# Two more score banks, AV on the banks of wo and FFN, and a new order of the units in each step

## The chip, the cores and the metric

The kernel runs on the 8 cores of one Trainium2 chip, the same program on each. Each core takes 2 of the 16 sequences; nothing is exchanged. The metric is the device time of the slowest core in microseconds. A profile is one execution, taken on the slowest core (core 2 here).

## The reference

`x` is (16, 2048, 1024), float32. The layer is attention with a sliding window of 256, residual, layer norm, a complex-valued linear layer, residual, layer norm.

```python
q = (x @ Wq + bq)      # 16 heads of 64;  k, v: 2 heads of 64
scores = q . k over the window (128 keys before, 127 after), zero-padded at the ends
out = softmax(scores) @ v;  attn = out @ Wo + bo
x = layernorm(x + attn)
real = xr @ WR.T - xi @ WI.T + b_r;  imag = xr @ WI.T + xi @ WR.T + b_i
x = layernorm(x + concat(real, imag))   # WR, WI: 512 x 512, unfolded from two small factors
```

## The kernel before, in words

One function, `schedule(E)`, is run once for each engine, and emits only that engine's instructions; the waits are on semaphores counted in it. So each engine has one queue, in the order in which the units are called, and the order of the calls is the schedule. It is written out by hand.

For each of the two batches (sequences of 2048), `emit_qkv(b, q)` computes the projections of 512 rows at a time: loads of x from GpSimd's queue, cast on ACT, transposes on TensorE through the one bank `pT`, and matmuls into `pW[0]`, `pW[1]` and `pB`. Blocks 0 and 1 come first, block 2 after step k = 5, block 3 after k = 9. In batch 0 `emit_wbuild` unfolds the FFN weights once.

Then 19 steps, k = 0 to 18, work on 128 rows each as a pipeline: scores of tile S = k, AV, wo and the first layer norm of tile P = k - 1, statistics of Q2 = k - 2, FFN and second layer norm of Q3 = k - 3. Its units:

- `sc_unit(b, S, c, pair)`: two matmuls (L534), heads of two quads, for the key block c (0 left, 1 own, 2 right); three blocks by two pairs make six score pairs in a step. They write `pS[0]` and `pS[1]`, and wait for `scb0` and `scb1`, that is for the exponentials of the pair before.
- `exp_unit`: two exponentials on ACT (L552) into EX. `mask_unit`: for c = 0 and 2, two multiplications on GpSimd (L568).
- `av_unit(b, P, quad)`: 12 small matmuls (L591) into `pS[2]` or `pS[3]`, which wait for `avb0` or `avb1`. `recip_unit` (L609) and `normts_unit` (four L619) read them on DVE and normalise.
- `attnT_unit`: eight transposes (L641) into `pT`, a copy on DVE (L649). `wo_unit(b, P, half)`: eight matmuls (L666) and the bias (L670) into `pW[half]`.
- `ln1_unit`: two additions that read `pW` (L714), the sum of squares (L679, in `lnstats`, which ln2out uses too), four tiny operations (L682 to L689). `rstd1_unit`: logarithm and exponential on ACT (L733, L738), three tiny ones on DVE (L745 to L751).
- `statT_unit(b, Q2)`: two transposes (L763, L765) of the row statistics into `pT` and a copy (L771). `x1t_unit(b, Q3)`: eight transposes (L788) into `pT` and a copy to x1T (L795).
- `ffn_unit(b, Q3, half)`: eight matmuls (L818) and two rows (L822, L825) into `pW[half]`; it waits for x1T.
- `ln2out_unit(b, Q3)`: two additions that read `pW` (L841), the sum of squares (L679), seven tiny operations, logarithm and exponential on ACT (L868, L873), r2c (L880), the output tile (L887), and the store of y, issued by GpSimd (L895) behind a wait for L887.

The five compute queues see the units of a step in the order that the diff shows on its removed side: in short, sc 1, x1t, AV 0, sc 2, AV 1, statT, ffn 0, recip and normts 0 and 1, sc 3, AV 2, ffn 1, sc 4, AV 3, recip and normts 2 and 3, attnT, sc 5, ln2out, wo 0, sc 6, wo 1, ln1, rstd1.

Of the kernel before, what the change touches and what calls it, by code (L numbers as in the profile page):

```python
# [9 lines left out]
AF = mybir.ActivationFunctionType  # L10
# [8 lines left out]
def build_nc(debug=False):  # L19
# [79 lines left out]
    expbias = sb("expbias", [128, 1], F32)  # L99
# [19 lines left out]
    pS = [nc.alloc_psum_tensor(f"pS{i}", [128, 512], F32).ap() for i in range(4)]  # L119
    pW = [nc.alloc_psum_tensor(f"pW{i}", [128, 512], F32).ap() for i in range(2)]  # L120
# [38 lines left out]
    def ap3(base_ap, offset, dims):  # L159
        return AP(base_ap.tensor, offset, dims)  # L160

    def schedule(E):
        cur = E.cur
        ten = E.h if cur == "t" else None
# [5 lines left out]
        if cur == "v":  # L170
# [4 lines left out]
            i = vec.memset(VB[:], 0.0)  # L175
# [5 lines left out]
            i = vec.memset(KT[:, 2176:2304], 0.0)  # L181
# [328 lines left out]
        def sc_unit(b, S, c, pair):  # L510
            parity = (S // 4) % 2
            kb = S - 1 + c
            qready = E.res(f"QT{parity}")["r"]
            kready = E.res(f"KT{S // 4}")["r"]
            knext = E.res(f"KT{min(S // 4 + 1, 3)}")["r"]
            i = None
            for gq in range(2):
                quad = pair * 2 + gq
                rowbase = 64 * gq
                tilegrp = pair * 2048  # L520
                if cur == "t":
                    if gq == 0:
                        if b == 0 and S == 0 and c == 0:
                            E.wait(ev_init_v)
                        if debug and b == 0 and S in (1, 2) and c == 0 and pair == 0:
                            E.wait(E.ev.get("dbg0"))
                        E.wait(qready)
                        E.wait(kready)
                        E.wait(knext)
                    E.wait(E.res(f"scb{quad % 2}")["f"])  # L530
                rhs = ap3(QT, rowbase * 8192 + parity * 4096 + tilegrp
                          + (S % 4) * 128, [[8192, 64], [512, 4], [1, 128]])
                lhsT = KT[rowbase:rowbase + 64, (kb + 1) * 128:(kb + 2) * 128]
                i = ten.matmul(pS[quad % 2][:, :], lhsT, rhs, start=True, stop=True,  # L534
                               tile_position=(rowbase, 0)) if cur == "t" else None
            ev_sc = E.inc("t", i if cur == "t" else None)
            E.ev[f"sc_{S % 2}_{c}_{pair}"] = ev_sc
            if S % 4 == 3 and c == 2 and pair == 1:
                E.res(f"QT{parity}")["f"] = ev_sc

        def exp_unit(b, S, c, pair):
            ev_sc = E.ev[f"sc_{S % 2}_{c}_{pair}"]
            for gq in range(2):
                quad = pair * 2 + gq
                exi = (S % 2) * 12 + c * 4 + quad
                rex = E.res(f"exfree{exi}")
                if cur == "s":
                    if b == 0 and S == 0 and c == 0 and pair == 0 and gq == 0:
                        sca.wait_ge(SEMH["v"], ev_init_v[1])
                    E.wait(ev_sc)  # L550
                    E.wait(rex["f"])
                    i = sca.activation(EX[:, exi * 512:(exi + 1) * 512],  # L552
                                       pS[quad % 2][:, :], AF.Exp, bias=expbias[:])
                ev_e = E.inc("s", i if cur == "s" else None)
                E.ev[f"exp_{S % 2}_{c}_{quad}"] = ev_e
                if gq == 1:
                    E.res(f"scb0")["f"] = E.ev[f"exp_{S % 2}_{c}_{pair * 2}"]
# [14 lines left out]

        def av_unit(b, S, quad):
            g = quad % 2
            bank = 2 + quad % 2
            vready = E.res(f"VB{S // 4}")["r"]
            vnext = E.res(f"VB{min(S // 4 + 1, 3)}")["r"]
            if cur == "t":
                E.wait(E.res(f"avb{quad % 2}")["f"])
                E.wait(vready)  # L580
                E.wait(vnext)
                for c in range(3):
                    key = ("msk" if c != 1 else "exp") + f"_{S % 2}_{c}_{quad}"
                    E.wait(E.ev[key])
            first = True
            i = None
            for c in range(3):
                kb = S - 1 + c
                exi = (S % 2) * 12 + c * 4 + quad
                for hh in range(4):  # L590
                    i = ten.matmul(  # L591
                        pS[bank][:, hh * 65:(hh + 1) * 65],
                        EX[:, exi * 512 + hh * 128: exi * 512 + (hh + 1) * 128],
                        VB[:, (kb + 1) * 130 + g * 65: (kb + 1) * 130 + (g + 1) * 65],
                        start=first, stop=(c == 2 and hh == 3)) if cur == "t" else None
                    first = False
            ev = E.inc("t", i if cur == "t" else None)
            E.ev[f"av_{S % 2}_{quad}"] = ev
            for c in range(3):
                E.res(f"exfree{(S % 2) * 12 + c * 4 + quad}")["f"] = ev  # L600

        def recip_unit(b, S, quad):
            ring = S % 2
            i = None
            if cur == "v":
                E.wait(E.ev[f"av_{S % 2}_{quad}"])
                if quad == 0:
                    E.wait(E.res(f"attn{ring}")["f"])
                i = vec.reciprocal(Rrec[:, ring * 16 + quad * 4: ring * 16 + (quad + 1) * 4],  # L609
                                   ap3(pS[2 + quad % 2], 64, [[512, 128], [65, 4]]))  # L610
            E.inc("v", i)

        def normts_unit(b, S, quad):
            ring = S % 2
            bank = 2 + quad % 2
            E.bar("v")
            i = None
            for hh in range(4):
                i = vec.tensor_scalar(  # L619
                    attn[:, ring * 1024 + quadcol[quad] + hh * 64:  # L620
                         ring * 1024 + quadcol[quad] + (hh + 1) * 64],
                    ap3(pS[bank], hh * 65, [[512, 128], [1, 64]]),
                    Rrec[:, ring * 16 + quad * 4 + hh: ring * 16 + quad * 4 + hh + 1],
                    None, ALU.mult) if cur == "v" else None
            ev_nq = E.inc("v", i)
            E.res(f"avb{quad % 2}")["f"] = ev_nq
            if quad == 3:
                E.res(f"attn{ring}")["r"] = ev_nq
                E.ev[f"nq_{ring}"] = ev_nq
# [270 lines left out]
        for b in range(NB):  # L900
# [12 lines left out]
            for k in range(19):  # L913
# [3 lines left out]
                    exp_unit(b, S, 0, 0)  # L917
                if 0 <= Q3 < 16:
                    x1t_unit(b, Q3)
                if 0 <= P < 16:  # L920
                    av_unit(b, P, 0)
                if S < 16:
                    sc_unit(b, S, 0, 1)
                    exp_unit(b, S, 0, 1)
                    mask_unit(b, S, 0, 0)
                    mask_unit(b, S, 0, 1)
                if 0 <= P < 16:
                    av_unit(b, P, 1)
                if 0 <= Q2 < 16:
                    statT_unit(b, Q2)  # L930
                if 0 <= Q3 < 16:
                    ffn_unit(b, Q3, 0)
                if 0 <= P < 16:
                    recip_unit(b, P, 0)
                    recip_unit(b, P, 1)
                    normts_unit(b, P, 0)
                    normts_unit(b, P, 1)
                if S < 16:
                    sc_unit(b, S, 1, 0)
                    exp_unit(b, S, 1, 0)  # L940
# [130 lines left out]
```

How the kernel before makes its waits and increments, by code:

```python
        def bar(self, name):  # L143
            if self.cur == name:
                self.h.wait_ge(SEMH[name], self.c[name])
# [1 line left out]
        def wait(self, ev):  # L147
            if ev is None:
                return
            if isinstance(ev, list):
                for e in ev:
                    self.wait(e)
                return
            self.h.wait_ge(SEMH[ev[0]], ev[1])
# [7 lines left out]
    def schedule(E):  # L162
# [4 lines left out]
        gps = E.h if cur == "g" else None  # L167
        syn = E.h if cur == "sync" else None
        if cur == "v":
            vec.memset(expbias[:], -32.0)
            vec.memset(neghalf[:], -0.5)
            vec.memset(ones_row[:], 1.0)
            vec.memset(ones_col[:], 1.0)
            i = vec.memset(VB[:], 0.0)
            i.then_inc(SEMH["v"], 1)
            vec.wait_ge(SEMH["v"], E.c["v"] + 1)
            vec.memset(ap3(VB, 64, [[2340, 128], [130, 18]]), 1.0)
            vec.memset(ap3(VB, 129, [[2340, 128], [130, 18]]), 1.0)
            vec.memset(KT[:, 0:128], 0.0)
# [22 lines left out]
        E.inc("db", i, 16)  # L203
        i = syn.dma_start(brow_st[0:1, :], bo_d.rearrange("(o f) -> o f", o=1)) \
            if cur == "sync" else None
        ev_bo = E.inc("db", i, 16)
        if cur == "s":
            sca.wait_ge(SEMH["db"], ev_bo[1])
            i = sca.copy(bo_row[:], brow_st[:])
        ev_borow = E.inc("s", i if cur == "s" else None)
        if cur == "sync":
            syn.wait_ge(SEMH["s"], ev_borow[1])
        i = syn.dma_start(brow_st[0:1, 0:512], br_d.rearrange("(o f) -> o f", o=1)) \
```

## Time and profile before

| what | us |
|---|---|
| median of the runs (2 runs, 1473.8 to 1477.1) | 1475.5 |
| the profiled execution | 1476.7 |
| its span, first to last instruction, slowest core | 1475.1 |
| spans of the 8 cores | 1452.2 to 1475.1 |
| TensorE matmul busy | 880.6 (60%) |
| DVE busy | 581.2 (39%) |
| ACT busy | 394.5 (27%) |
| GpSimd busy | 349.9 (24%) |

The granted clock of TensorE is a mean of 0.71 of full speed on this core; full speed is 2.4 GHz and 0.50 is 1.2 GHz. No engine is busy for the whole span, so the shares don't say what sets the time; the waits within a step have to be read. DMA engines are nearly idle in the loop (some 18 GB/s in a steady step).

### The profile page before, as it was taken

What the parts mean: (1) busy time and instruction counts of PE and PEld (TensorE: products, weight loads), DVE (VectorE), ACT (ScalarE), POOL (GpSimd) and SP (SyncE); (2) the same over time, 40 slices, a digit from 0 to 9 for tenths busy, and PEclk for the clock granted to TensorE, in tenths of its full rate; (3) what the DMA queues carried; (4) which work ended last, traced back from release to release, by engine and by line L of the source; (5) the groups of instructions that cost most, each with busy time, mean ns of one, the idle gap of its engine ahead of it and who ended that gap; (6) DMA issues with size and microseconds to landing.
All of it is one profiled execution on the core that took longest, in us unless ns stands there. A gap on an engine that the chain in (4) does not pass through costs nothing.

```text
span 1475.1 us, 17792 instructions; the slowest of 8 cores (1452.2 to 1475.1 us)
## 1 busy us (share of the span) xinstructions
PE 880.6 (60%) x4650; PEld 364.0 (25%) x4712; DVE 581.2 (39%) x1764; ACT 394.5 (27%) x675; POOL 349.9 (24%) x324
## 2 busy tenths in 40 slices
PE   0066335666576658666755576666667657576663
PEld 0032001222232223222221232222332223222221
DVE  0011442355335541665454101365154533644553
ACT  2332113332232322222210234322322223222200
POOL 0000003343223421334210104333042222432310
PEclk9997555677696668776666686677776668766677
DMA  4520000000200020000000300000100020000000
GB/s 125 178 80 1 0 1 0 1 15 16 72 1 29 15 72 1 15 30 15 15 15 29 100 29 1 1 15 28 59 16 15 15 71 1 30 15 15 15 29 29
DMA packets 15873, 44.56 MB, mean 30 GB/s; under 512 B 3091, under 2 KB 5539, under 8 KB 15782
## 3 DMA queue, kind: packets, MB, share of 16 engines
q0 software_dynamic: 9216, 33.56, 6.2%
q1 hardware_dynamic: 6566, 9.87, 2.4%
q8 instruction: 46, 0.75, 0.2%
q14 instruction: 45, 0.37, 0.1%
HBM read 26.65 MB, written 16.78 MB: 29 GB/s over the span
## 4 chain that ended last, share of the span: by engine, by line
PE 42%; DVE 25%; issue 13%; ACT 9%; DMA 7%; POOL 1%; DVEq 1%; ACTq 0%; SPq 0%; POOLq 0%
PE pW L818 12%; PE pW L440 9%; DVE scr L679 8%; PE pS L534 5%; ACT EX L552 4%; DMA xs<-x 4%; DVE attn L619 4%; PE pS L591 3%; PE pW L666 3%; DVE pre L841 2%; PE pT L641 2%; DVE pre1b L714 2%; PE pW L822 2%; DMA xs<-wq 1%; PE pW L825 1%
## 5 line engine op out<-in xcount | busy, mean ns | idle before, releaser
L552 ACT ACTIVATE EX<-pS,expbias 128x512 bf16<-128x512 f32 x384 | 242.1, 681 | 358.0 <-PE pS L534 357.9
L568 POOL TENSOR_TENSOR EX<-EX,maskr_s 128x512 bf16<-128x512 bf16 x128 | 170.3, 1354 | 350.7 <-ACT EX L552 350.1
L568 POOL TENSOR_TENSOR EX<-EX,maskl_s 128x512 bf16<-128x512 bf16 x128 | 143.4, 1151 | 397.0 <-ACT EX L552 396.7
L534 PE MATMUL pS<-QT,KT 64*128 64x512 bf16 x384 | 121.2, 489 | 139.5 <-ACT EX L552 137.9
L666 PE MATMUL pW<-wo_sb,attnT 128*128 128x512 bf16 x480 | 160.1, 492 | 45.9 <-ACT EX L552 41.9
L440 PE MATMUL pW<-XT,wq_sb 128*128 128x512 bf16 x512 | 129.4, 420 | 9.0 <-DVE XT L420 9.0
L410 PE MATMUL pT<-identb,x_tm 128*128 128x128 bf16 x256 | 32.4, 306 | 156.1 <-ACT x_tm L400 140.8
L619 DVE TENSOR_SCALAR attn<-pS,Rrec 128x64 bf16<-128x64 f32 x512 | 110.1, 278 | 14.4 <-DVE attn L619 0.5
L609 DVE RECIPROCAL Rrec<-pS 128x4 f32<-128x4 f32 x128 | 19.9, 172 | 225.6 <-PE pS L591 225.1
L818 PE MATMUL pW<-wrt,x1T 128*128 128x512 bf16 x226 | 88.4, 525 | 22.7 <-DVE x1T L795 13.3
L679 DVE SCALAR_TENSOR_TENSOR scr<-pre1b 128x1024 bf16<-128x1024 bf16 x32 | 90.7, 2835 | 3.3
L591 PE MATMUL pS<-VB,EX 128*128 128x65 bf16 x1536 | 85.3, 216 | 7.0 <-ACT EX L552 2.9
L666 PEld LDWEIGHTS pW<-wo_sb,attnT 128*128 128x128 bf16 x512 | 55.5, 118 | 133.3 <-issue 111.3
L499 DVE COPY VB<-pT 128x128 bf16<-128x128 bf16 x32 | 7.3, 228 | 191.9 <-PE pT L493 191.9
L591 PEld LDWEIGHTS pS<-VB,EX 128*128 128x128 bf16 x1536 | 69.8, 112 | 46.2 <-issue 44.6
L641 PE MATMUL pT<-identb,attn 128*128 128x128 bf16 x256 | 31.4, 299 | 80.0 <-DVE attn L619 80.0
L534 PEld LDWEIGHTS pS<-QT,KT 64*128 64x128 bf16 x384 | 24.9, 97 | 218.1 <-issue 216.9
L420 DVE COPY XT<-pT 128x1024 bf16<-128x1024 bf16 x32 | 22.1, 691 | 134.2 <-PE pT L410 134.2
L449 ACT ACTIVATE QT<-pW,bq_sb 128x512 bf16<-128x512 f32 x64 | 44.0, 687 | 112.9 <-PE pW L440 112.9
L440 PEld LDWEIGHTS pW<-XT,wq_sb 128*128 128x128 bf16 x512 | 53.7, 106 | 83.0 <-issue 34.6
L895 POOL DMA_DIRECT2D y<-outst x32 | 18.9, 591 | 210.8 <-DVE outst L887 203.4
L410 PEld LDWEIGHTS pT<-identb,x_tm 128*128 128x128 bf16 x256 | 24.8, 138 | 163.5 <-issue 163.5
(104 smaller groups left out, 936.5 us busy)
## 6 DMA issues: line engine op xcount, KB each, us to landing
xs<-x POOLq DMA_DIRECT2D x32, 512.0 KB, 4.3
y<-outst POOLq DMA_DIRECT2D x32, 512.0 KB, 3.0
wstage<-wq SPq DMA_DIRECT2D x4, 512.0 KB, 4.2
xs<-wq SPq DMA_DIRECT2D x4, 512.0 KB, 4.5
wstage<-wo SPq DMA_DIRECT2D x4, 512.0 KB, 4.1
xs<-wo SPq DMA_DIRECT2D x4, 512.0 KB, 4.1
wstage<-wk SPq DMA_DIRECT2D x1, 512.0 KB, 4.6
xs<-wv SPq DMA_DIRECT2D x1, 512.0 KB, 4.2
```

The source lines that it names most:

```text
L410: i = ten.transpose(pT[:, c * 128:(c + 1) * 128], x_tm[:, slot * D + c * 128: slot * D + (c + 1) * 128], identb[:]) if cur == "t" else None
L440: i = ten.matmul(pW[bank][:, :], wq_sb[:, c * 1024 + t * 128: c * 1024 + (t + 1) * 128], rhsXT(c), start=(c == 0), stop=(c == 7)) \
L449: i = sca.add(QT[:, parity * 4096 + t * 512: parity * 4096 + (t + 1) * 512], pW[bank][:, :], bq_sb[:, t:t + 1])
L534: i = ten.matmul(pS[quad % 2][:, :], lhsT, rhs, start=True, stop=True, tile_position=(rowbase, 0)) if cur == "t" else None
L552: i = sca.activation(EX[:, exi * 512:(exi + 1) * 512], pS[quad % 2][:, :], AF.Exp, bias=expbias[:])
L568: i = gps.tensor_mul(EX[:, exi * 512:(exi + 1) * 512], EX[:, exi * 512:(exi + 1) * 512], m[:]) \
L591: i = ten.matmul(pS[bank][:, hh * 65:(hh + 1) * 65], EX[:, exi * 512 + hh * 128: exi * 512 + (hh + 1) * 128], VB[:, (kb + 1) * 130 + g * 6 ...
L619: i = vec.tensor_scalar(attn[:, ring * 1024 + quadcol[quad] + hh * 64: ring * 1024 + quadcol[quad] + (hh + 1) * 64], ap3(pS[bank], hh * 65 ...
L641: i = ten.transpose(pT[:, c * 128:(c + 1) * 128], attn[:, ring * 1024 + c * 128: ring * 1024 + (c + 1) * 128], identb[:]) if cur == "t" el ...
L666: ten.matmul(pW[half][:, :], attnT[:, ring * 1024 + c * 128: ring * 1024 + (c + 1) * 128], wo_sb[:, c * 1024 + half * 512: c * 1024 + (hal ...
L679: lambda: vec.scalar_tensor_tensor(scr[:], pre_getter(), 1.0, pre_getter(), ALU.mult, ALU.mult, accum_out=stt[:, c0 + 2:c0 + 3]),
L818: ten.matmul(pW[half][:, :], x1T[:, ring * 1024 + c * 128: ring * 1024 + (c + 1) * 128], wsrc[:, wc * 512:(wc + 1) * 512], start=(c == 0), ...
```

## The change

`scb` becomes four resources, one for each quad, and scores use `pS[0]` to `pS[3]`. `av_unit`, `recip_unit` and `normts_unit` use `pW[quad % 2]` in place of `pS[2 + quad % 2]`, under the resource of `pW`, which projections, wo and FFN use too. The units of a step come in another order: FFN and ln2out early, AV in two groups behind ln2out, statT behind attnT.

```diff
-                    E.wait(E.res(f"scb{quad % 2}")["f"])
+                    E.wait(E.res(f"scb{quad}")["f"])
-                i = ten.matmul(pS[quad % 2][:, :], lhsT, rhs, start=True, stop=True,
+                i = ten.matmul(pS[quad][:, :], lhsT, rhs, start=True, stop=True,
...
-                if gq == 1:
-                    E.res(f"scb0")["f"] = E.ev[f"exp_{S % 2}_{c}_{pair * 2}"]
-                    E.res(f"scb1")["f"] = ev_e
+                E.res(f"scb{quad}")["f"] = ev_e
...
-            bank = 2 + quad % 2
+            pbank = pW[quad % 2]
-                E.wait(E.res(f"avb{quad % 2}")["f"])
+                E.wait(E.res(f"pW{quad % 2}")["f"])
...
-            E.res(f"avb{quad % 2}")["f"] = ev_nq
+            E.res(f"pW{quad % 2}")["f"] = ev_nq
...
                     exp_unit(b, S, 0, 0)
                 if 0 <= Q3 < 16:
                     x1t_unit(b, Q3)
-                if 0 <= P < 16:
-                    av_unit(b, P, 0)
+                    ffn_unit(b, Q3, 0)
                 if S < 16:
                     sc_unit(b, S, 0, 1)
                     exp_unit(b, S, 0, 1)
+                if 0 <= Q3 < 16:
+                    ffn_unit(b, Q3, 1)
+                if S < 16:
                     mask_unit(b, S, 0, 0)
                     mask_unit(b, S, 0, 1)
+                if 0 <= Q3 < 16:
+                    ln2out_unit(b, Q3)
+                if S < 16:
+                    sc_unit(b, S, 1, 0)
+                    exp_unit(b, S, 1, 0)
                 if 0 <= P < 16:
+                    av_unit(b, P, 0)
                     av_unit(b, P, 1)
-                if 0 <= Q2 < 16:
-                    statT_unit(b, Q2)
-                if 0 <= Q3 < 16:
-                    ffn_unit(b, Q3, 0)
+                if S < 16:
+                    sc_unit(b, S, 1, 1)
+                    exp_unit(b, S, 1, 1)
                 if 0 <= P < 16:
                     recip_unit(b, P, 0)
                     recip_unit(b, P, 1)
                     normts_unit(b, P, 0)
                     normts_unit(b, P, 1)
+                    av_unit(b, P, 2)
+                    av_unit(b, P, 3)
                 if S < 16:
-                    sc_unit(b, S, 1, 0)
-                    exp_unit(b, S, 1, 0)
+                    sc_unit(b, S, 2, 0)
+                    exp_unit(b, S, 2, 0)
+                    mask_unit(b, S, 2, 0)
                 if 0 <= P < 16:
-                    av_unit(b, P, 2)
-                if 0 <= Q3 < 16:
-                    ffn_unit(b, Q3, 1)
-                if S < 16:
-                    sc_unit(b, S, 1, 1)
-                    exp_unit(b, S, 1, 1)
-                if 0 <= P < 16:
-                    av_unit(b, P, 3)
                     recip_unit(b, P, 2)
                     recip_unit(b, P, 3)
                     normts_unit(b, P, 2)
                     normts_unit(b, P, 3)
                     attnT_unit(b, P)
-                if S < 16:
-                    sc_unit(b, S, 2, 0)
-                    exp_unit(b, S, 2, 0)
-                    mask_unit(b, S, 2, 0)
-                if 0 <= Q3 < 16:
-                    ln2out_unit(b, Q3)
+                if 0 <= Q2 < 16:
+                    statT_unit(b, Q2)
                 if 0 <= P < 16:
                     wo_unit(b, P, 0)
```

## Rows read from the trace of the kernel before

**Rows 1.** Timeline: L733 of batch 0 k = 2, and of batch 1 k = 15.

Columns of a timeline: start in us, length in us, engine, line, operation, output and inputs, shape, count of instructions merged into the row; in brackets the idle time of the engine before it, and what ended it.

```profile
299.52 0.20 ACT L733 ACTIVATE st<-st 128x1 f32<-128x1 f32 x1 [4.14 <-DVE st L689]
...
1410.88 0.20 ACT L733 ACTIVATE st<-st 128x1 f32<-128x1 f32 x1 [5.84 <-DVE st L689]
```

**Rows 2.** Timeline: the passage from one steady step to the next, batch 0.

```profile
688.01 0.39 PE L670 MATMUL pW<-bo_row,ones_row 1*128 1x512 bf16 x1
...
688.86 0.69 DVE L714 SCALAR_TENSOR_TENSOR pre1b<-pW,x_tm 128x512 bf16<-128x512 f32 x1
688.89 0.60 POOL L895 DMA_DIRECT2D y<-outst  x1 [3.56 <-DVE outst L887]
...
689.51 2.27 POOL L568 TENSOR_TENSOR EX<-EX,maskr_s 128x512 bf16<-128x512 bf16 x2
689.66 3.21 DVE L679 SCALAR_TENSOR_TENSOR scr<-pre1b 128x1024 bf16<-128x1024 bf16 x1
...
694.08 0.20 ACT L733 ACTIVATE st<-st 128x1 f32<-128x1 f32 x1 [5.84 <-DVE st L689]
...
695.34 0.69 DVE L795 COPY x1T<-pT 128x1024 bf16<-128x1024 bf16 x1
...
695.39 1.16 PE L534 MATMUL pS<-QT,KT 64*128 64x512 bf16 x2 [5.57 <-ACT EX L552]
```

**Rows 3.** Timeline: the rest of the same step.

```profile
697.43 0.31 PE L765 MATMUL pT<-identb,spair 128*1 128x128 bf16 x1
...
702.16 0.61 PE L534 MATMUL pS<-QT,KT 64*128 64x512 bf16 x2
702.70 0.84 PE L591 MATMUL pS<-VB,EX 128*128 128x65 bf16 x12
...
703.35 1.90 PE L818 MATMUL pW<-wit,x1T 128*128 128x512 bf16 x4
...
706.92 0.39 PE L534 MATMUL pS<-QT,KT 64*128 64x512 bf16 x2
707.25 0.54 PE L591 MATMUL pS<-VB,EX 128*128 128x65 bf16 x12
...
707.90 0.18 DVE L609 RECIPROCAL Rrec<-pS 128x4 f32<-128x4 f32 x1 [4.06 <-PE pS L591]
708.19 1.83 DVE L619 TENSOR_SCALAR attn<-pS,Rrec 128x64 bf16<-128x64 f32 x8
710.27 1.01 PE L641 MATMUL pT<-identb,attn 128*128 128x128 bf16 x8 [2.48 <-DVE attn L619]
...
711.46 0.69 DVE L649 COPY attnT<-pT 128x1024 bf16<-128x1024 bf16 x1 [1.44 <-PE pT L641]
...
713.28 3.05 PE L666 MATMUL pW<-wo_sb,attnT 128*128 128x512 bf16 x7 [1.46 <-ACT EX L552]
...
718.74 0.39 PE L670 MATMUL pW<-bo_row,ones_row 1*128 1x512 bf16 x1
```

**Rows 4.** Busy time by stretch: the 10 us after that step's long gap.

Columns: stretch, its length, busy us (and instructions) of PE, PEld, DVE, ACT, POOL, granted clock, DMA share, GB/s.

```profile
695.40:705.40 10.00, 9.60 (x44) 3.60 (x46) 2.99 (x13) 2.96 (x5) 4.47 (x4) 0.50 0.01 2
```

**Rows 5.** Timeline: single operations in other steps (FFN, k = 17, k = 0, k = 1).

```profile
615.40 1.02 PE L818 MATMUL pW<-wit,x1T 128*128 128x512 bf16 x4
...
794.55 0.69 DVE L841 SCALAR_TENSOR_TENSOR pre<-pW,pre1b 128x512 f32<-128x512 f32 x1 [3.79 <-PE pW L825]
...
800.33 0.68 DVE L795 COPY x1T<-pT 128x1024 bf16<-128x1024 bf16 x1
...
892.57 1.27 ACT L552 ACTIVATE EX<-pS,expbias 128x512 bf16<-128x512 f32 x2 [0.88 <-PE pS L534]
...
921.89 1.23 DVE L679 SCALAR_TENSOR_TENSOR scr<-pre1b 128x1024 bf16<-128x1024 bf16 x1
```

More of the change, by code:

```diff
@@ L552, in exp_unit @@
                     i = sca.activation(EX[:, exi * 512:(exi + 1) * 512],
-                                       pS[quad % 2][:, :], AF.Exp, bias=expbias[:])
+                                       pS[quad][:, :], AF.Exp, bias=expbias[:])
                 ev_e = E.inc("s", i if cur == "s" else None)
                 E.ev[f"exp_{S % 2}_{c}_{quad}"] = ev_e
-                if gq == 1:
-                    E.res(f"scb0")["f"] = E.ev[f"exp_{S % 2}_{c}_{pair * 2}"]
-                    E.res(f"scb1")["f"] = ev_e
+                E.res(f"scb{quad}")["f"] = ev_e
         def mask_unit(b, S, c, pair):
@@ L591, in av_unit @@
                     i = ten.matmul(
-                        pS[bank][:, hh * 65:(hh + 1) * 65],
+                        pbank[:, hh * 65:(hh + 1) * 65],
                         EX[:, exi * 512 + hh * 128: exi * 512 + (hh + 1) * 128],
@@ L609, in recip_unit @@
                 i = vec.reciprocal(Rrec[:, ring * 16 + quad * 4: ring * 16 + (quad + 1) * 4],
-                                   ap3(pS[2 + quad % 2], 64, [[512, 128], [65, 4]]))
+                                   ap3(pW[quad % 2], 64, [[512, 128], [65, 4]]))
             E.inc("v", i)
@@ L614, in normts_unit @@
             ring = S % 2
-            bank = 2 + quad % 2
             E.bar("v")
@@ L621, in normts_unit @@
                          ring * 1024 + quadcol[quad] + (hh + 1) * 64],
-                    ap3(pS[bank], hh * 65, [[512, 128], [1, 64]]),
+                    ap3(pW[quad % 2], hh * 65, [[512, 128], [1, 64]]),
                     Rrec[:, ring * 16 + quad * 4 + hh: ring * 16 + quad * 4 + hh + 1],
```

## The prediction

> **What bounds the kernel now.** I read four views: the groups of instructions by line, the timeline of one steady step, a table of busy time by stretch, and the start times of one landmark instruction in every step. The landmark is the logarithm of the first layer norm on ACT (L733).
>
> The landmark shows that the loop is periodic. Between the first and last rows of [rows 1], and leaving out the four gaps that hold a block of projections, the gaps of full steps (k = 3 to 15, without k = 6 and 10) are 22, from 27.5 to 31.1 us; their sum is 655.2 us, so 29.8 us each. Fifteen of the 22 are between 30.6 and 31.1 us, so I work on such a step.
>
> In that step TensorE finishes the second half of wo at 688.40 (688.01 + 0.39, [rows 2]). The same point one step on is 719.13 ([rows 3]): 30.73 us. The reader is to see three things.
> - TensorE waits 5.57 us before the second score pair (L534, [rows 2]). What it waits for is a chain: the last L714, L679 (3.21 us), four tiny DVE operations, L733 and L738 on ACT, and only then the exponential, which stands behind them on ACT. From wo's end to that pair: 695.39 - 688.40 = 6.99 us. It is not only a matter of banks; the serial layer norm sets it.
> - From there to the fourth AV group (707.25) TensorE is nearly gapless for 11.86 us, first at 1.2 GHz: granted clock 0.50 over 10 us after the gap ([rows 4]). All ten matmuls of an FFN half then take about 4.5 us (702.16 - 697.43, less 0.2 for the second transpose of statistics); at 2.4 GHz four take 1.02 us ([rows 5]), so ten take 2.4.
> - The second layer norm (ln2out) runs on DVE while TensorE computes wo. It costs TensorE only the 1.39 us between the attnT copy (711.46) and wo's first matmul (712.85: its record is missing, the seven left begin one 0.43 us later at 713.28).
>
> **The change part by part.**
>
> *Four score banks.* They remove the wait of a score pair on the exponential of the pair before. In the steady step that wait coincides with the layer-norm chain, so what it is worth depends on what now stands ahead of the second pair. In the order after, this is ffn 0. It needs x1T, and the copy that makes it (L795) stands behind the same chain on DVE, at 695.34. That is later than the exponential. So TensorE still idles, a little longer relative to the chain. In k = 0 and 1 there is no FFN: the exponentials now follow each other without the 0.88 us that stands before each pair ([rows 5]). With seven to eight pairs before wo, that is about 6 us per batch, -12 us in all. Nothing else hides there: ACT has nothing to do but these.
>
> *The y DMA in GpSimd's queue.* This one helps. The issue of y (L895) stood ahead of the masks of the last pair, and waited for ln2out, so these masks started at 689.51 and L679, which began at 689.66, took 3.21 us ([rows 2]). Where nothing delays the masks, as in a step without ln2out, the same L679 takes 1.23 us ([rows 5]). With ln2out early, the y issue is long over when these masks come; they start after the first exponential, about 1.3 us before wo's end, take 2.26 us, and end at about +0.9 us, where L679 begins. I take 1.23. The other bound is 3.21. The Trainium skill, page "SBUF — State Buffer", section "SBUF: two separate sides", has these two engines exclude each other for a whole instruction, while the row could also be read as slowing; the end of the masks (691.78) plus 1.23 is 693.0, and L679 ended at 692.87. The sum is 34.0 by a free port, 36.0 by a taken one.
>
> *AV moves onto pW.* AV, wo and FFN now pass through the same two banks in turn. AV 0 can't start before ln2out's L841 has read FFN half 0, nor AV 2 before normts has read AV 0. Before, AV had its own banks.
>
> *ln2out moves ahead of recip and normts on DVE.* This is the costly edit. Behind ln2out on DVE now stand recip 0 and 1, normts 0 and 1; AV 2 and 3 wait for these. ACT queues behind it too (the two tiny functions stand ahead of exp of the third pair), but its 1.25 us pair ends before normts does. ln2out's cover was wo (some 6 us of TensorE); its new cover is score pair 3, AV 0, AV 1 and score pair 4, under 3 us. The length comes from [rows 5]: in k = 17 the last L841 begins at 794.55 and DVE is free for the next copy at 800.33, 5.78 us with no masks beside it. In the new order masks of pairs 1 and 2 end about when L841 half 1 starts, so I take this and not the 0.5 us more of the steady step.
>
> *statT moves behind attnT.* Both use the one pT bank, so its two transposes wait for attnT's copy, and wo stands behind them: 0.3 us. Its result is first used in the next step.
>
> **The sum of one new step**, from wo's end to wo's end:
> 1. wo's end to ffn 0: 0.12 to L714, 0.80 to L679 (688.86 to 689.66), 1.23, then 2.47 to the x1T copy (692.87 to 695.34), 0.69 copy, 0.12: 5.4.
> 2. ffn 0 after that idle, at 1.2 GHz: 4.5.
> 3. Score pair 2: 702.70 - 702.16 = 0.5.
> 4. ffn 1: 706.92 - 703.35 = 3.6, as now (part of it at each clock).
> 5. To AV 2: 0.12, ln2out 5.78, two reciprocals 0.35 (one is 0.29), normts 0 0.92 (half of 1.83), 0.12: 7.3.
> 6. AV 3 waits for normts 1, 0.92, then 708.19 - 707.25 = 0.94, a little more at 1.2 GHz: 2.0.
> 7. normts 2 and 3 to attnT: 710.27 - 708.19 = 2.1.
> 8. attnT 1.19, copy 0.69, 0.12, statT 0.3: 2.3.
> 9. wo 0, score pair, wo 1 in the same order as now: 719.13 - 712.85 = 6.3.
>
> Together 34.0 us. (By part: item 1 saves 1.6, items 2 to 5 with the first 0.92 of item 6 replace 11.86 by 16.8, item 8 saves 0.3, the rest is clock.) Against the mean of 29.8 that is +4.2, times 22: +92. In the four steps after projections item 1 doesn't count in either kernel; 16.8 - 11.9 - 0.3 is +4.7 each, +19. In k = 16 the score pairs are missing: +3.5 each, +7. In k = 18, x1t has to wait for statT's copy on pT: +1 per batch, +2. The start gives -12. Sum +108. The profiled execution took 1476.7 us (span 1475.1), 1.2 above the median of the runs. 1476.7 + 108 = **1585 us**.
>
> **Rivals.**
>
> *A. L679 stays at 3.21* (masks still beside it). For it: the margin is only some 0.1 us. Against: wo 1 at 1.2 GHz gives the masks still more time. 26 steps by 2.0: +52, 1637 us. Chance 0.12.
>
> *B. TensorE stays at 1.2 GHz.* New idle stretches of about 4.5, 5 and 2 us per step; the row after such an idle shows 0.50 for 10 us ([rows 4]). ffn 1 then is 4.5 (+0.9), wo with its pair 18 x 0.43 + 0.5 = 8.3 (+2.0), AV +0.2: 37.1 per step. 28 steps by 3.1: +87, 1672 us. Against it: wo 1 runs fast today after smaller gaps. Chance 0.10. The Trainium skill, page "TensorE: Matmul & The Clock Gate", section "Why this matters for your kernels", asks for no idle gaps between bursts of matmuls, since a gap brings back the half clock; by that rule alone B would be the forecast, and [rows 4] agree for the 10 us after the gap, not for wo 1.
>
> *C. TensorE at 2.4 GHz in all FFN and wo*, since the FFN halves are now nearly together. Items 2, 3, 4, 8, 9 become 2.4, 0.3, 2.4, 2.0, 4.6 (2.15 + 0.3 + 2.15, from 9 x 0.24) and 6 loses 0.1: 28.4. 22 by -1.4 is -31, with +12, -2, -12 for the rest: 1444 us, not slower. It decides only if the clock rises at once after the idle, against [rows 4]. With half of that effect the time is 1515. Chance 0.05.
>
> *D. The bank wait was the real limit.* TensorE's 5.57 us are put down to ACT's exponential. If ffn 0 were ready by then, they would go: 22 x (29.8 - 25.2) and the start, about 1360 us. The Trainium skill, page "Perfetto Trace Analysis", section "Optimization Strategy", reads a gap that repeats as a possible lack of PSUM. The order on DVE speaks against it: L795 starts at 695.34, after L679 and L733. Chance 0.04.
>
> **How the numbers follow.** The forecast has 0.69; its own range, from half of the overlaps and of the clock terms, is 1550 to 1620. For 8 in 10 I leave out B, C and D (0.19) and take in A: **1535 to 1655 us**. Faster than before by over 2% (about what a measurement of this kernel tells from no change): D and half of C, 0.06. Within 2%: the other half of C and what no case names, 0.05. Slower: 0.89.
>
> **What would show it.** In the profile after: a period of about 34 us between the L733; ffn 0 waiting for L795; DVE going from L887 straight into L609, and AV 2 waiting for L619, some 5 us idle; L679 from pre1b at about 1.2 us; the masks of the last pair starting without L895 before them; k = 0 shorter. Wrong would be: AV 2 without a wait, L679 at 3 us, or a granted clock far from 0.65 to 0.7.

## The result

| kernel | median of its runs, us | ratio to before (95% interval) |
|---|---|---|
| before | 1474.1 (10 runs) | 1 |
| after | 1643.1 (11 runs) | 1.115 (1.112 to 1.118) |

The change makes the kernel 169 us slower. The forecast was 1585 us in a range of 1535 to 1655: the sign and the mechanism were right, and the loss was taken at 108 us, 61 too little (the time itself 58 too low, since the forecast started from one execution of 1476.7 us). In the experiments below every ratio is to the kernel before as it ran in the same round (medians of 1475 to 1481 us).

The landmark of [rows 1], the logarithm of the first layer norm (L730 in this kernel), gives the gaps of the same 22 full steps: 32.6 to 37.2 us, 35.6 on average, where before had 29.8 and the forecast 34.0. The steady step beside [rows 2, 3] is below, from the timeline of the kernel after (core 0). First from wo's end (723.24 + 0.39 = 723.63) to the FFN:

```profile
723.24 0.39 PE L667 MATMUL pW<-bo_row,ones_row 1*128 1x512 bf16 x1
...
723.80 0.69 DVE L711 SCALAR_TENSOR_TENSOR pre1b<-pW,x_tm 128x512 bf16<-128x512 f32 x1 [2.14 <-PE pW L667]
...
724.61 1.23 DVE L676 SCALAR_TENSOR_TENSOR scr<-pre1b 128x1024 bf16<-128x1024 bf16 x1
...
727.04 0.20 ACT L730 ACTIVATE st<-st 128x1 f32<-128x1 f32 x1 [4.36 <-DVE st L686]
...
728.30 0.69 DVE L792 COPY x1T<-pT 128x1024 bf16<-128x1024 bf16 x1
...
729.35 1.87 PE L815 MATMUL pW<-wrt,x1T 128*128 128x512 bf16 x4 [4.85 <-DVE x1T L792]
```

The first FFN matmul waits 4.85 us for the copy of x1T, which comes at the end of the layer-norm chain on DVE. The sum of squares (L676 here, L679 before) takes 1.23 us and no longer 3.21. Then the middle of the step, where the new wait is:

```profile
738.85 0.61 PE L534 MATMUL pS<-QT,KT 64*128 64x512 bf16 x2
739.03 0.69 DVE L838 SCALAR_TENSOR_TENSOR pre<-pW,pre1b 128x512 f32<-128x512 f32 x1 [4.33 <-PE pW L822]
...
744.81 0.24 DVE L607 RECIPROCAL Rrec<-pW 128x4 f32<-128x4 f32 x2
745.16 1.83 DVE L616 TENSOR_SCALAR attn<-pW,Rrec 128x64 bf16<-128x64 f32 x8
...
746.72 1.76 PE L589 MATMUL pW<-VB,EX 128*128 128x65 bf16 x24 [4.92 <-DVE attn L616]
```

DVE is inside ln2out from 739.03 (its last L838) to 744.81, 5.78 us, to the hundredth what [rows 5] gave; the reciprocals and normts follow, and TensorE idles 4.92 us before AV 2. Over the whole run, the groups by line show it on the AV matmuls (busy us, mean ns, then idle time of the engine before them and who ended it). The first fence is before, the second after:

```profile
L591 PE MATMUL pS<-VB,EX 128*128 128x65 bf16 x1536 | 85.3, 216 | 7.0 <-ACT EX L552 2.9 <-POOL EX L568 1.5
```

```profile
L589 PE MATMUL pW<-VB,EX 128*128 128x65 bf16 x1536 | 90.1, 223 | 180.5 <-DVE attn L616 150.1 <-DVE pre L838 14.6 <-POOL EX L566 5.8
L815 PE MATMUL pW<-wrt,x1T 128*128 128x512 bf16 x256 | 111.5, 585 | 136.0 <-DVE x1T L792 136.0
L676 DVE SCALAR_TENSOR_TENSOR scr<-pre1b 128x1024 bf16<-128x1024 bf16 x32 | 39.2, 1225 | 3.3
```

AV's idle went from 7 to 181 us, the FFN's is 136 us. The wait of the score matmuls on ACT (same view, L534), 138 us before, is 10.5 now, and the time came back at the next two places. Last, busy time by stretch of that step (columns as in [rows 4]): the whole step, then from ffn 0 to score pair 3, the idle before AV 2, AV 2 to wo, and wo.

```profile
723.60:759.20 35.60, 22.55 (x119) 8.92 (x118) 14.08 (x51) 8.26 (x16) 9.45 (x10) 0.62 0.04 15
...
729.35:739.40 10.05, 10.05 (x25) 2.54 (x25) 1.07 (x3) 1.27 (x2) 3.52 (x4) 0.50 0.00 0
741.80:746.60 4.80, 0.00 (x0) 0.00 (x0) 3.20 (x16) 2.81 (x6) 0.60 (x1) 0.50 0.00 2
746.70:753.30 6.60, 3.50 (x37) 2.37 (x38) 3.06 (x13) 1.27 (x2) 2.26 (x2) 0.50 0.19 76
753.30:759.20 5.90, 5.90 (x23) 2.02 (x22) 0.98 (x3) 1.27 (x2) 1.16 (x2) 0.79 0.00 0
```

TensorE ran at 1.2 GHz (0.50) for the 10 us of FFN, busy all the time, and up to wo. Before, the same 10 us after the gap were at 0.50 too, but only the first half of the FFN and a part of the second fell into them. Over the 22 full steps the second half (ffn 1, from its first matmul to the end of its last row) took 3.2 us on average before and 3.9 after.

Where the 169 us are: 22 full steps by 5.8 is 127; the four gaps with projections are 28 longer (70 to 75 us, before 65 to 67); from the landmark of k = 15 to the last second layer norm (L865, before L868) it takes 66 us in each batch in place of 56 and 53, +22; from the first exponential of a batch to its first landmark 29.1 in place of 34.6, -11. That is 166, and so is the difference of the two profiled spans (1641.5 and 1475.1).

### The profile page after: what moved, and what is told of

It reads as the page before. It is cut to its first block, busy times and chain, and to the rows that moved or that the text cites. A ratio compares the mean times of both kernels' runs of the same rounds, so it can differ in the third digit from the quotient of the medians.

```text
span 1641.5 us, 17854 instructions; the slowest of 8 cores (1623.4 to 1641.5 us)
## 1 busy us (share of the span) xinstructions
PE 936.6 (57%) x4712; PEld 376.0 (23%) x4712; DVE 525.6 (32%) x1764; ACT 389.2 (24%) x675; POOL 325.2 (20%) x324
## 4 chain that ended last, share of the span: by engine, by line
PE 49%; DVE 24%; issue 12%; DMA 6%; ACT 6%; DVEq 1%; POOL 1%; SPq 0%; ACTq 0%; POOLq 0%
PE pW L815 13%; PE pW L663 10%; PE pW L440 8%; DVE attn L616 5%; DVE scr L676 5%; DMA xs<-x 3%; PE pW L589 3%; PE pS L534 2%; PE pT L638 2%; PE pW L819 2%; PE pW L667 1%; DVE pre L838 1%; DVE attnT L646 1%; DVE x1T L792 1%; PE pW L822 1%
## 5 line engine op out<-in xcount | busy, mean ns | idle before, releaser
L566 POOL TENSOR_TENSOR EX<-EX,maskr_s 128x512 bf16<-128x512 bf16 x128 | 144.6, 1149 | 304.3 <-ACT EX L552 304.1
L589 PE MATMUL pW<-VB,EX 128*128 128x65 bf16 x1536 | 90.1, 223 | 180.5 <-DVE attn L616 150.1
L815 PE MATMUL pW<-wrt,x1T 128*128 128x512 bf16 x256 | 111.5, 585 | 136.0 <-DVE x1T L792 136.0
L663 PE MATMUL pW<-wo_sb,attnT 128*128 128x512 bf16 x512 | 176.3, 507 | 2.4 <-DVE attnT L646 2.4
L838 DVE SCALAR_TENSOR_TENSOR pre<-pW,pre1b 128x512 f32<-128x512 f32 x64 | 44.3, 691 | 264.6 <-PE pW L822 264.6
L589 PEld LDWEIGHTS pW<-VB,EX 128*128 128x128 bf16 x1536 | 74.7, 116 | 206.9 <-issue 206.4
L410 PE MATMUL pT<-identb,x_tm 128*128 128x128 bf16 x256 | 32.3, 306 | 147.7 <-ACT x_tm L400 131.5
L616 DVE TENSOR_SCALAR attn<-pW,Rrec 128x64 bf16<-128x64 f32 x512 | 110.2, 278 | 15.1 <-DVE Rrec L607 1.4
L534 PE MATMUL pS<-QT,KT 64*128 64x512 bf16 x384 | 106.5, 490 | 11.9 <-ACT EX L552 10.5
L711 DVE SCALAR_TENSOR_TENSOR pre1b<-pW,x_tm 128x512 bf16<-128x512 f32 x64 | 44.2, 691 | 182.7 <-PE pW L667 182.7
L815 PEld LDWEIGHTS pW<-wrt,x1T 128*128 128x128 bf16 x256 | 31.6, 132 | 189.1 <-issue 185.3
L865 ACT ACTIVATE st<-st 128x1 f32<-128x1 f32 x32 | 6.5, 203 | 255.1 <-DVE st L853 255.1
```

The lines of the kernel that those rows point to most:

```text
L534: i = ten.matmul(pS[quad][:, :], lhsT, rhs, start=True, stop=True, tile_position=(rowbase, 0)) if cur == "t" else None
L566: i = gps.tensor_mul(EX[:, exi * 512:(exi + 1) * 512], EX[:, exi * 512:(exi + 1) * 512], m[:]) \
L589: i = ten.matmul(pbank[:, hh * 65:(hh + 1) * 65], EX[:, exi * 512 + hh * 128: exi * 512 + (hh + 1) * 128], VB[:, (kb + 1) * 130 + g * 65: ...
L616: i = vec.tensor_scalar(attn[:, ring * 1024 + quadcol[quad] + hh * 64: ring * 1024 + quadcol[quad] + (hh + 1) * 64], ap3(pW[quad % 2], hh ...
L663: ten.matmul(pW[half][:, :], attnT[:, ring * 1024 + c * 128: ring * 1024 + (c + 1) * 128], wo_sb[:, c * 1024 + half * 512: c * 1024 + (hal ...
L711: i = vec.scalar_tensor_tensor(pre1b[:, p3 * 1024 + half * 512: p3 * 1024 + (half + 1) * 512], pW[half][:, :], 1.0, x_tm[:, slot * D + hal ...
```

## The experiments

The theory (serial): each of two DVE chains, ln2out and ln1 with rstd1, stands ahead of work that TensorE needs next, and TensorE's order has nothing to put beside it. The rivals: AV's sharing of pW; the number of score banks; TensorE's clock.

**1. ln2out in two.** The kernel after; only the two additions of ln2out stay ahead. The rest of it (sums, ACT, output tile) goes under wo, and the issue of y behind the last masks.

```diff
+        def ln2rest_unit(b, S):
...
                 if 0 <= Q2 < 16:
                     statT_unit(b, Q2)
+                if 0 <= Q3 < 16:
+                    ln2rest_unit(b, Q3)
                 if 0 <= P < 16:
                     wo_unit(b, P, 0)
...
                     mask_unit(b, S, 2, 1)
+                if 0 <= Q3 < 16:
+                    y_unit(b, Q3)
```

> The kernel after, with ln2out cut in two: its two additions that read pW stay where they are, the rest (sum of squares, tiny operations, ACT, output tile) moves to behind attnT and statT, where wo covers it on TensorE; y is issued behind the last masks. Serial theory (ln2out stands ahead of the reciprocals and normts 0 and 1 on DVE): these then start about 3.4 us earlier in each step, the period falls from 35.6 to about 32.2 us, 28 steps give -95: about 1548 us. Rival (AV sharing pW with FFN and wo is what costs): AV still waits for the same two additions on the same banks, so about 1640 us remains.

Measured 1528.4 us, ratio 1.037 (1.034 to 1.040): 115 us came back, 95 were expected. The mean full step is 31.0 us. AV still shares pW, so sharing isn't what costs these 115 us. Nor is it the later issue of y: the sum of squares (L676 from pre1b) took 1.48 us on average here and 1.23 in the kernel after. What is left of AV's idle (75 us, by the same group) the view puts down mostly to ACT; but over the full steps AV 2 starts 0.7 us after the end of normts 0, here as in the kernel after, so it is still DVE that ends it. No run separates the 54 us that this kernel still lies above before; ffn 0 waits 151 us for x1T here, more than in the kernel after.

**2. The order after, the banks of before.**

```diff
...
-                    E.wait(E.res(f"scb{quad}")["f"])
+                    E.wait(E.res(f"scb{quad % 2}")["f"])
...
-            pbank = pW[quad % 2]
+            pbank = pS[2 + quad % 2]
```

> The order of the units as in the kernel after, with the banks of before (two score banks, AV on pS 2 and 3). Serial theory: the order alone makes the steady step, so the period stays within 0.5 us of 35.6, and only the start of each batch loses what the four score banks gave there: 1640 to 1665 us. Rival 1 (sharing pW costs): near 1500 us. Rival 2 (four score banks help in each step, hidden by the order): over 1700 us.

Measured 1656.8 us, ratio 1.123 (1.119 to 1.128). The mean full step is 35.1 us, half a microsecond less than after. So in a steady step the banks give nothing and cost at most 0.5; the order makes the step. The score matmuls wait 138 us for ACT, as before, and AV only 57 in place of 181: with two score banks TensorE meets the delay of ln2out mostly at score pair 4 (113 of the 138 us), which waits for the exponentials of pair 3, and these stand behind ln2out's functions on ACT. With four it meets the delay at AV 2. What the four score banks bring is at the start of each batch: 29.1 us to the first landmark in the kernel after, 37.2 here, 16 us in two batches.

**3. Before, y issued late.** Nothing but the place of one DMA issue on GpSimd's queue.

```diff
...
                     mask_unit(b, S, 2, 1)
+                if 0 <= Q3 < 16:
+                    y_unit(b, Q3)
```

> The kernel before, with only the issue of y moved behind the masks of the last score pair on GpSimd's queue. Port theory (L679 of the first layer norm waits for the masks, and these wait for the issue of y): L679 from pre1b falls from about 3.2 to about 1.3 us in every full step and TensorE's wait before the second score pair by as much: 24 to 26 steps by 1.9, about 1428 us. Rival (another chain ends at the same time, or the masks just come later): within 0.5% of 1474 us.

Measured 1424.7 us, ratio 0.967 (0.964 to 0.969), the mean full step 27.2. The row of the sum of squares, by the groups by line of this kernel:

```profile
L679 DVE SCALAR_TENSOR_TENSOR scr<-pre1b 128x1024 bf16<-128x1024 bf16 x32 | 53.2, 1662 | 3.3
```

It took 2.84 us on average before. The issue of y, which only waited, cost before 50 us, since it held the masks back until DVE needed the port. But the expected time was hit in part by luck: in most full steps the row fell from 3.21 to 1.88 us, not to 1.3, because these masks still end after it has begun. The wait of the score matmuls (all of L534) fell by 29 us, from 139.5 to 110.7. Another part is TensorE's clock (granted clock over 300 to 900 us: 0.716 before, 0.745 here): ffn 1 took 2.5 us on average in a full step, in place of 3.2.

**4. Before, ln2out early.** Banks and order of before, only ln2out moved ahead of reciprocals and normts 2 and 3.

```diff
...
                     av_unit(b, P, 3)
+                if 0 <= Q3 < 16:
+                    ln2out_unit(b, Q3)
+                if 0 <= P < 16:
                     recip_unit(b, P, 2)
...
-                if 0 <= Q3 < 16:
-                    ln2out_unit(b, Q3)
```

> The kernel before, its banks and its order, with only ln2out moved ahead of the reciprocals and normts 2 and 3. Serial theory: normts 2 and 3 start about 5 us later; wo no longer waits for L841 (-0.3), L714 not for L887 (-0.3), and L679 runs without masks beside it (-1.9): +2.5 us per step, 28 steps, about 1545 us. Rival (the position of ln2out is not what costs in the kernel after, the rest of the new order or the banks are): 1430 to 1475 us.

Measured 1513.8 us, ratio 1.027 (1.024 to 1.029): the sign was right, the size (expected 1545) was not. The timeline of one step:

```profile
700.12 0.59 POOL L895 DMA_DIRECT2D y<-outst  x1 [11.88 <-DVE Rrec L609]
701.91 1.01 PE L641 MATMUL pT<-identb,attn 128*128 128x128 bf16 x8 [7.90 <-DVE attn L619]
...
710.96 1.23 DVE L679 SCALAR_TENSOR_TENSOR scr<-pre1b 128x1024 bf16<-128x1024 bf16 x1
```

attnT's wait is 7.90 us, in [rows 3] it is 2.48: +5.4. y leaves before the last masks, and the sum of squares is down to 1.23. Kernel 3 has most of that gain too (1.66 on average), so the move's own price is about 4 against 3: 89 us. One reordering made the two effects together, and the visible +40 us hides a loss of twice the size.

**5. Filler matmuls.** The kernel after, 12 unused matmuls into pB before ffn 0 and before AV 2.

```diff
...
                     x1t_unit(b, Q3)
+                    fill_unit(12)
                     ffn_unit(b, Q3, 0)
...
                     normts_unit(b, P, 1)
+                    fill_unit(12)
                     av_unit(b, P, 2)
```

> The kernel after, with 12 extra matmuls of 512 columns into the idle bank pB before ffn 0 and 12 before AV 2, where TensorE idles 4.9 us each; their results are not used, nothing of the computation changes. Clock theory (what the step costs beyond my sum is the 1.2 GHz that follows each idle stretch): ffn 0 and ffn 1 fall from about 4.5 to 2.4 us each, wo 0 by about 1: the period falls by 3 to 5 us, to about 31.5; about 1525 us. Rival (the clock follows something else, or the fillers end after the waits that they cover, 12 x 0.43 is 5.2 us): 1643 us or up to 20 us more.

Measured 1584.6 us, ratio 1.073 (1.069 to 1.077): 58 us faster with 768 matmuls more, and only half of what was expected. The mean granted clock from 300 to 900 us is 0.80, in the kernel after 0.68. The timeline after a filled gap:

```profile
740.69 1.02 PE L822 MATMUL pW<-wrt,x1T 128*128 128x512 bf16 x4 [2.29 <-DVE x1T L792]
741.55 1.60 PE L822 MATMUL pW<-witn,x1T 128*128 128x512 bf16 x4
...
746.28 1.91 PE L822 MATMUL pW<-wrt,x1T 128*128 128x512 bf16 x4
```

ffn 0 starts fast (four matmuls in 1.02 us); TensorE had been busy up to 2.3 us before. Then it slows while it is busy, and ffn 1 is at 1.2 GHz (1.91). Over the full steps ffn 0 took 3.2 us (4.4 in the kernel after) and ffn 1 3.7 (3.9), where 2.4 was expected of both. So the clock is a real part of the loss: it can't be more than some of it, as kernel 1 won 115 us at a mean clock of 0.70 (after: 0.69). Why it fell within a busy stretch, these runs don't settle.

**6. The wait that ends last, last.** The kernel after; in `av_unit` one line moves behind five waits that are long over.

```diff
...
-                E.wait(E.res(f"pW{quad % 2}")["f"])
                 E.wait(vready)
                 E.wait(vnext)
                 for c in range(3):
                     ...
                     E.wait(E.ev[key])
+                E.wait(E.res(f"pW{quad % 2}")["f"])
```

> The kernel after, with the wait of AV for its bank (the one that ends last) moved behind its five other waits, which are long over. AV 2 began 0.64 us after the end of normts 0, ffn 0 (two waits behind) 0.36 us after its copy, attnT (one behind) 0.25. Theory (each satisfied wait that stands behind the last one costs TensorE's queue about 0.1 us): AV 2 starts 0.4 to 0.5 us earlier, 28 steps: about 1630 us, AV 2's idle of 4.9 becomes 4.5. Rival (the 0.64 us has another cause): within 0.2% of 1643 us.

Measured 1614.1 us, ratio 1.094 (1.089 to 1.098), 29 us faster than after, where 13 were expected. The timeline of this kernel:

```profile
735.51 1.83 DVE L616 TENSOR_SCALAR attn<-pW,Rrec 128x64 bf16<-128x64 f32 x8
...
736.51 1.79 PE L589 MATMUL pW<-VB,EX 128*128 128x65 bf16 x24 [5.31 <-DVE attn L616]
```

normts 0 ends at 736.43 (half of the 1.83), AV 2 starts 0.08 us later; in the kernel after it was 0.64 (746.08 to 746.72). That is 0.56 us for five waits, 0.11 each on average, and 16 us over 28 steps. All 22 full steps show it: from ffn 1's end to AV 2 they take 7.39 us on average in place of 7.95. The idle that L838 ends (before AV 1) fell as well, from 14.6 to 5.0 us, but AV 2 comes behind ln2out on DVE all the same, so this gave the full steps nothing. The rest goes, as far as the full steps show, with TensorE's clock: they are now a mix of 32.3 and 36 us, and the two FFN halves, otherwise unchanged, take 0.5 us less per step (4.4 and 3.8 us in the kernel after, 4.2 and 3.4 here, each to the next score pair), wo 0.2 more. Why more of the steps have the higher clock isn't shown.

**7. Before, rstd1 out of the way, and 8. with y late.** Two score banks, AV on its own banks. x1t goes between the halves of wo, rstd1 behind ffn 0 of the next step, statT behind ffn 1.

```diff
...
                     ffn_unit(b, Q3, 0)
+                if 0 <= Q2 < 16:
+                    rstd1_unit(b, Q2)
...
+                if 0 <= Q2 < 16:
+                    x1t_unit(b, Q2)
                 if 0 <= P < 16:
                     wo_unit(b, P, 1)
                     ln1_unit(b, P)
-                    rstd1_unit(b, P)
```

> The kernel before and its banks. rstd1 (its two ACT functions stand ahead of the next step's first exponential) moves to behind ffn 0 of the next step, x1t to between the two halves of wo, ahead of ln1 on DVE, and statT behind ffn 1. Theory (TensorE's 5.57 us before the second score pair is the layer-norm chain, not the score banks): with two score banks as before, that wait shrinks to some 1 us; the step falls by 4 to 6 us, 24 to 26 steps: 1340 to 1380 us. Rival (the two score banks make that wait): it stays, 1460 us or more.

> The last kernel with y issued behind the last masks as well. If the layer-norm chain is off TensorE's path there, the 1.9 us that L679 loses no longer count: within 0.7% of that kernel. If it is still on it, 20 to 45 us faster.

Kernel 7 measured 1476.1 us, ratio 1.000 (0.997 to 1.003): the expectation missed by 100 us. Kernel 8 measured 1341.2 us, ratio 0.910 (0.905 to 0.915). Neither expectation foresaw that one DMA issue would be worth 135 us. In kernel 7 the wait before the second score pair did shrink, from 5.57 to 0.52 and 0.21 us (the whole of L534 from 139.5 to 32.0), so the layer-norm chain and not the two banks had made it. But look at what came in its place, from its timeline:

```profile
670.73 2.26 POOL L568 TENSOR_TENSOR EX<-EX,maskr_s 128x512 bf16<-128x512 bf16 x2
...
671.45 0.37 PE L534 MATMUL pS<-QT,KT 64*128 64x512 bf16 x1 [0.52 <-ACT EX L552]
671.48 7.03 DVE L679 SCALAR_TENSOR_TENSOR scr<-pre1b 128x1024 bf16<-128x1024 bf16 x1
672.02 0.37 PE L534 MATMUL pS<-QT,KT 64*128 64x512 bf16 x1 [0.21 <-ACT EX L552]
...
672.96 4.46 POOL L568 TENSOR_TENSOR EX<-EX,maskl_s 128x512 bf16<-128x512 bf16 x4
...
682.90 0.82 PE L591 MATMUL pS<-VB,EX 128*128 128x65 bf16 x12 [7.07 <-DVE attn L619]
```

The exponentials now come at once, so the masks of the next step follow on those of the last pair without a break: six, from 670.73 to 677.42. The sum of squares waits for all of them and takes 7.03 us, and AV 2 waits 7.07 for normts behind it. With y's issue between the two groups of masks (kernel 8) DVE gets the port first, the row is

```profile
683.88 2.66 POOL L568 TENSOR_TENSOR EX<-EX,maskr_s 128x512 bf16<-128x512 bf16 x2 [2.47 <-ACT EX L552]
...
686.34 1.28 DVE L679 SCALAR_TENSOR_TENSOR scr<-pre1b 128x1024 bf16<-128x1024 bf16 x1
686.49 0.59 POOL L899 DMA_DIRECT2D y<-outst  x1
...
687.10 4.86 POOL L568 TENSOR_TENSOR EX<-EX,maskl_s 128x512 bf16<-128x512 bf16 x4
```

and the mean full step is 24.4 us.

**9 and 10. The sums of ln1 later too, and 10. with AV's wait last.** Before AV 2, kernel 8 still waited 2.5 us for normts.

```diff
...
                     normts_unit(b, P, 1)
+                if 0 <= Q2 < 16:
+                    ln1stats_unit(b, Q2)
...
+                if 0 <= Q2 < 16:
+                    rstd1_unit(b, Q2)
```

> The last kernel of the call before (rstd1, x1t, statT and y moved, 1341 us), with the sum of squares and the tiny operations of ln1 moved too, behind normts 0 and 1 of the next step. There AV 2 still waited 2.5 us in each step for normts, which stood behind L679 to L751 on DVE. Serial theory (what stands ahead of normts 0 and 1 on DVE is paid in full, since AV 2 waits for them): 26 steps by about 2.3, 1280 us. Rival (the masks of the next step then run beside L679, which takes 3 to 7 us, and normts 2 and 3 wait instead): 1330 us or more.

> The same, with AV's wait for its bank behind its other waits. If each wait behind the last one costs 0.11 us, as in the kernel after, but AV 2 no longer idles, nothing changes: within 0.5% of the same kernel without it. If AV still wakes after an idle: 5 to 15 us faster.

Measured 1344.1 us (0.912, 0.906 to 0.918) and 1343.1 us (0.911, 0.906 to 0.916): nothing against the 1341 of kernel 8, where 9 was expected at 1280. The wait before AV 2 is gone, but rstd1 came later with the sums, and statT, which had not waited, now waits 1.24 us for it and the next score pair and AV 3 come later too (timeline):

```profile
689.69 0.22 PE L768 MATMUL pT<-identb,spair 128*1 128x128 bf16 x1 [1.24 <-DVE spair L756]
```

The mean full step is 24.3 us, as in kernel 8 (24.4). A wait was moved, not removed. In kernel 10 AV no longer woke from an idle, and the order of its waits made no difference, as expected for that case.

**11 and 12. The kernel after, both chains out of the way.** Kernel 1, with x1t and rstd1 moved as in kernel 7 (rstd1 to behind ffn 1 here); 12 also has AV's wait last.

> The kernel after with four score banks and AV on pW, ln2out cut in two and y late (1528 us), and now also x1t between the halves of wo and rstd1 behind ffn 1 of the next step. Serial theory (the two idle stretches of the kernel after are these two DVE chains, not the banks): ffn 0's wait of 5 us goes, 26 steps by about 4.5: near 1410 us. Rival (sharing pW between wo, FFN and AV costs the rest, because ffn 0 now waits for L714 and AV for L838 in turn): 1480 us or more.

> The fastest kernel so far (1333 us: four score banks, AV on pW, ln2out in two, x1t and rstd1 moved, y late), with AV's wait for its bank behind its five others. There TensorE idles before AV 0 (1.3 us, behind L838) and AV 2 (1.6 us), both ended by that wait. If each wait behind it costs 0.11 us: about 0.5 us at each, 28 steps by 0.8 to 1.1, some 25 us: about 1307 us. If the five others are hidden there: within 0.5% of 1333 us.

Measured 1332.9 us (0.903, 0.896 to 0.909) and 1291.1 us (0.875, 0.871 to 0.880). Kernel 12 is the fastest of all, 12.5% below before and 352 us below after, with the banks of the kernel after and most of its order. Its mean full step is 23.0 us, that of 11 is 24.2. Both were expected later than they came: 11 near 1410, 12 at 1307. In the timeline of 12, here one full step, ffn 0 starts right behind wo and a score pair, and the sum of squares has the port:

```profile
652.54 0.39 PE L667 MATMUL pW<-bo_row,ones_row 1*128 1x512 bf16 x1
...
653.57 1.02 PE L815 MATMUL pW<-wrt,x1T 128*128 128x512 bf16 x4 [0.33 <-DVE pre1b L711]
...
654.04 1.28 DVE L676 SCALAR_TENSOR_TENSOR scr<-pre1b 128x1024 bf16<-128x1024 bf16 x1
...
659.66 0.52 PE L589 MATMUL pW<-VB,EX 128*128 128x65 bf16 x12 [0.66 <-DVE pre L838]
...
661.44 1.83 DVE L616 TENSOR_SCALAR attn<-pW,Rrec 128x64 bf16<-128x64 f32 x8
...
662.45 0.55 PE L589 MATMUL pW<-VB,EX 128*128 128x65 bf16 x12 [0.95 <-ACT EX L552]
```

(The last row names ACT, but AV 2 starts 0.1 us after normts 0, half of the L616 row, ends.) From wo's end to ffn 0 a full step takes 0.35 us on average (5.8 in the kernel after), from ffn 1's end to AV 2 3.9 (7.95). The FFN halves take 2.4 us each in 11 and 12, full speed, so part of what 11 and 12 won beyond the moved waits is TensorE's clock: the expectation of 11 counted the wait alone.

Against 11, kernel 12 won 42 us where about 25 were expected. The idle before AV 0 is 0.66 us here and 1.34 in a step of 11, the idle before AV 2 0.95 and 1.45: both places gain, about 1.2 us together, which is what the mean full step gained. Over 28 steps that is 34 of the 42 us.

## Why the prediction was right, and by how much it was short

By its own numbered items, in the step shown above, and in brackets as the mean of the 22 full steps (together 35.6 us in both, for 34.0):

1. wo's end to ffn 0: 5.7 us (mean 5.8; forecast 5.4). L676 at 1.23, as taken. The 0.3 is mostly the start of TensorE after the copy, 0.36 us and not 0.12: two more waits stand behind the one on x1T.
2. ffn 0: 4.5 (mean 4.4; forecast 4.5).
3. Score pair: 0.5 (0.5; 0.5).
4. ffn 1: 4.5 (mean 3.8; forecast 3.6). In the step shown this is the item that was mis-sized most, but the steps differ: it took 4.3 to 4.5 us in ten of the 22, 3.7 to 4.0 in eight, and 2.4, full speed, in four. I took its duration from [rows 3], where the clock rises within ffn 1; in the new order ffn 1 comes 5 us after the idle and not 8, and here it is wholly at 1.2 GHz.
5. To AV 2: 7.9 (mean 7.95; forecast 7.3). On the average step this is the item that was mis-sized most. ln2out was 5.78 exactly. The short term is the start of TensorE after normts 0, taken as 0.12 and measured at 0.64, with five waits behind the one on the bank; experiment 6 shows them.
6. AV 2 to normts 2 and 3: 2.2 (2.2; forecast 2.0).
7. 2.1 (2.1; 2.1).
8. attnT, copy, statT: 2.3 (2.3; 2.3).
9. wo: 5.9 (mean 6.6; forecast 6.3). It is about 5.9 where ffn 1 is slowest and about 7.0 in most other steps, so items 4 and 9 nearly even out from step to step.

Over the 22 steps the short term is 1.6 us each, 35 us of the 58: about 0.65 from item 5, 0.35 from item 1, 0.3 from item 9, 0.2 each from items 4 and 6, and 0.1 back from item 2. The steps with projections cost +28 and not +19; items 4 and 5 act there too, some 3 us of the 9, and the rest isn't taken apart. The end of the batches (k = 16 to 18) cost +22 and not +9. Most of this miss is k = 16, where I took off too much for the missing score pairs: its landmark came 35.7 and 35.6 us after that of k = 15, before 27.2 and 27.4, +17 for the +7 of the forecast. A step without score pairs is as long as one with them (35.7 us from wo's end to wo's end, before 29.7), as TensorE's two waits for the DVE chains are still there (5.2 us before ffn 0, 5.7 before AV 2). k = 17 and 18 cost +5.5 and not +2. The start gave -11, as forecast (-12).

Two things about the number were luck. The sum was built on a step of 30.7 us and set against the mean of 29.8, so it assumed, without saying so, that the shorter steps of before (eight of the 22, 27.5 to 28.7 us) would be gone; they are, the shortest is 32.6. And 1643 us lies outside the range that I gave the mechanism itself (1550 to 1620). It lies inside 1535 to 1655 because that range took in rival A, which did not happen. (The list of the gaps was slightly misread: 14 and not 15 of them lie between 30.6 and 31.1 us, their sum is 655.9; the mean stays.)

Rival A (the sum of squares stays at 3.21) is refuted: all 32 are at 1.225 us on average (the L676 group above). The forecast left open whether L679 waits for the masks or runs slowly beside them. The runs settle it: in [rows 2] it ends 1.09 us after the last mask (692.87 and 691.78), in experiment 7 1.09 us after the sixth, in experiment 8 1.08 after the second (687.62 and 686.54), and so in every step of these kernels and of kernel 3 in which it is delayed. It waits, and then needs the same time. The rule of the Trainium skill that the forecast weighed against [rows 2] (page "SBUF — State Buffer", section "SBUF: two separate sides": the two engines exclude each other for the whole instruction) agrees with these runs, but with six GpSimd instructions in a row DVE did not get in between two of them: 7.03 us, where an exclusion by single instructions could be read to give some 2.4 (one mask of 1.13 and 1.23).

Rival B (the half clock throughout) is true only in part: ffn 1 was wholly at 1.2 GHz in ten of the 22 full steps, but wo 1 took 2.2 to 2.8 us in all of them, near full speed. Rival C is refuted by the 0.50 of the FFN stretch, and by ffn 0, which took 3.6 us or more in every full step. Rival D (banks) is refuted by experiments 2, 7 and 11 together: with two score banks the wait vanishes when the chain is moved, and with four it stays when it isn't.

The reason that I gave for what L679 does to the kernel before was right in mechanism, too, and it was worth about what I had made of it under rival A (2.0 us in each of 26 steps, 52 us): experiment 3, where part of the gain is the clock's, is 50 us.

## What to carry to other kernels

In a hand-ordered pipeline of engines read, for each engine, what stands ahead of the instruction that TensorE waits for, and follow it back over ACT: here two serial chains of tiny operations, some 5 us each, decided the time, and giving banks to the matmuls in front of them moved the wait. Cut such a chain after the part that frees the bank and put the rest beside long matmuls (kernels 1, 11, 12). Look at GpSimd's queue for issues that wait, and at whether its elementwise work meets DVE's; and when a matmul is known to wake from an idle, let the wait that ends last be the last one written.

## What was not expected of the hardware

- A wait behind one that was just released costs TensorE's queue about 0.11 us (the average of five) even when it is long satisfied: 0.64 us against 0.08 from the release to the first matmul, for five waits moved (experiment 6).
- DVE's sum of squares (bf16, from and to SBUF) took 1.23 us alone, 3.2 us beside two masks on GpSimd, and 7.03 us beside six in a row: it ended 1.09 us after the last of the six (677.42 to 678.51). Copies and additions from PSUM beside such masks kept their 0.69 us (L792 at 728.30 in the kernel after).
- TensorE's granted clock fell to 1.2 GHz within a stretch in which it was busy, some microseconds after an idle of 2.3 us (experiment 5).
